# The split of the negated maxima in attention 0: two-input operations, in two parts

**Trace summary.** One profiled execution on the slowest core, in us unless ns is written; L12 is line 12 of the kernel. 1 busy time (PEld: TensorE's weight loads), 2 busy tenths in 40 slices (PEclk: granted clock), 3 DMA queues, 4 the chain that ended last, 5 costly groups with the idle time before them and its releaser, 6 DMA issues. The chain is left out here.

```text
span 897.1 us, 17153 instructions
## 1 busy us (share of the span) xinstructions
PE 753.0 (84%) x5738; PEld 510.2 (57%) x5738; DVE 633.3 (71%) x1423; ACT 540.4 (60%) x1195; POOL 389.8 (43%) x484
## 2 busy tenths in 40 slices
PE   4368989889889879578999999759999866999996
PEld 3223323333333322477889999637777655878884
DVE  3076876887886772668777776247888866888985
ACT  0215655665666555466888888448888644555553
POOL 3543543344432300105221000079999653777674
PEclk9999976997997795789999999979999887999999
DMA  5465533443343200300000000000000070365430
GB/s 137 59 82 79 80 56 53 61 68 57 62 65 58 37 4 1 114 21 1 1 1 2 1 2 1 1 2 2 2 1 2 1 192 3 108 169 134 118 106 24
DMA packets 81178, 44.19 MB, mean 49 GB/s; under 512 B 7121, under 2 KB 79298, under 8 KB 80962
## 3 DMA queue, kind: packets, MB, share of 16 engines
q1 hardware_dynamic: 81090, 43.07, 23.8%
HBM read 27.83 MB, written 2.25 MB: 34 GB/s over the span
## 5 line engine op out<-in xcount | busy, mean ns | idle before, releaser
L597 DVE TENSOR_REDUCE att_negmax<-att_p_max 128x2 f32<-128x512 f32 x256 | 172.0, 689 | 75.2 <-PE att_p_max L481 71.5
L682 ACT ACTIVATE att_probs<-att_p_sT 128x1024 f32<-128x1024 f32 x128 | 130.9, 1025 | 80.8 <-PE att_p_sT L487 80.1
L481 PE MATMUL att_p_max<-att0p_QK 48*128 48x256 bf16 x512 | 112.3, 315 | 45.6 <-DVE att_negmax L597 30.6
L2057 POOL TENSOR_TENSOR moe_z_lo<-moe_z,moe_z_hi 128x512 fp32r<-128x512 f32 x64 | 96.8, 1523 | 55.2 <-ACT moe_z_hi L2010 54.4
L487 PE MATMUL att_p_sT<-att0p_QK 51*128 51x256 bf16 x512 | 111.2, 313 | 0.0
L481 PEld LDWEIGHTS att_p_max<-att0p_QK 48*128 48x128 bf16 x512 | 29.8, 98 | 134.9 <-DVE att_negmax L597 76.5
L509 PE MATMUL att_p_o<-att_probs,att0p_V 128*32 128x256 f32 x1024 | 100.2, 471 | 0.2 <-ACT att_probs L682 0.2
L948 POOL TENSOR_TENSOR ffn0s_rstd<-ffn0s_var_eps,top_minus_half 128x2 f32<-128x2 f32 x16 | 11.7, 734 | 193.8 <-DVE ffn0s_var_eps L935 193.8
L902 PE MATMUL ffn0s_p_h<-ffn0s_u_hi,top_ffn_all 128*128 128x256 f32 x256 | 69.5, 305 | 17.3 <-DVE ffn0s_u_lo L1163 16.9
L1163 DVE TENSOR_TENSOR ffn0s_g_lo<-ffn0s_g,ffn0s_g_hi 128x512 fp32r<-128x512 f32 x64 | 49.6, 790 | 42.4 <-ACT ffn0s_g_hi L1107 41.0
L2048 DVE TENSOR_TENSOR moe_z<-moe_act_u,top_ffn_all 128x512 f32<-128x512 f32 x64 | 73.7, 1152 | 2.2
(11 more groups left out here) (250 smaller groups left out, 2004.3 us busy)
## 6 DMA issues: line engine op xcount, KB each, us to landing
top_ffn_all<-combine SPq DMA_DIRECT2D x32, 512.0 KB, 6.8
att0p_QK<-att_parts SPq DMA_DIRECT2D x192, 64.0 KB
top_X<-in_L_attn_x SPq DMA_DIRECT2D x4, 512.0 KB, 6.9
att_raw<-in_L_ffn_h_w SPq DMA_DIRECT2D x8, 256.0 KB, 3.9
out_x<-top_X SPq DMA_DIRECT2D x8, 256.0 KB, 2.3
top_wo_all<-gates SPq DMA_DIRECT2D x4, 256.0 KB
top_gbo_all<-gates SPq DMA_DIRECT2D x4, 256.0 KB
top_wo_all<-gates SPq DMA_DIRECT2D x1, 1024.0 KB, 6.2
```

Of the source, the lines that this page charges most:

```text
L481: mm = pe.matmul(bank(at)[:, i, :], QK[r][rows, g, 0, i * P:(i + 1) * P], QK[r][rows, g, 1, :], start=True, stop=True)
L597: dve.tensor_reduce(negmax[:, :, w, g], bank(at)[:], AX.X, ALU.max, negate=True).then_inc(drained, 1)
L682: act.activation(probs[g % 2][:, t % 2], p_sT[t % 2][:], ACT.Exp).then_inc(exped, 1)
L2057: pool.tensor_tensor(z_lo[e % RING][:], z[e % RING][:], z_hi[e % RING][:].bitcast(F32), ALU.subtract).then_inc(z_lo_ready, 1)
```

**Timings so far.**

- time, median of 3 (lowest to highest): 894.76 us (894.66 to 895.77)
- the profiled execution: its time, its span: 898.87 us, 897.1 us
- busy, TensorE / VectorE / ScalarE / GpSimd: 753.0 / 633.3 / 540.4 / 389.8 us
- mean granted TensorE clock, of full speed: 0.914
- maxima reductions (L597), 256: 172.0 us, 689 ns each; VectorE idle before them 75.2 us
- exponentials (L682), 128: 130.9 us, 1025 ns each
- first splits to last: 59.5 us to 332.2 us of the span

**Reference program.**

```python
h = _layernorm(x, axis=-1) * (1 + ca) + sa
q = (h @ Wq + bq).reshape(B, S, H, Dh)
latent = h @ Wl + bl
k = (latent @ Wk + bk).reshape(B, S, H, Dh)
v = (latent @ Wv + bv).reshape(B, S, H, Dh)
scores = jnp.einsum('bihd,bjhd->bhij', q, k) * SCALE
attn = jax.nn.softmax(scores, axis=-1)
out = jnp.einsum('bhij,bjhd->bihd', attn, v).reshape(B, S, D)
x = x + ga * (out @ Wo + bo)
...
```

**Change tried.** The two one-input copies of the split become two-input operations (the maximum of a tensor with itself), and the four operations are issued in two pairs: the first at slot 0, ahead of the first maximum of the next batch, the second at slot 1, behind it. The waits between them stay.

```diff
--- before.py
+++ after.py
@@ -44,7 +44,7 @@
 PES = {"back": 1, "max_turn": 3, "out": 5, "ln": 6, "q": 9, "k": 10, "v": 13, "O": 14,
        "pv_s": {14: (0, 0), 15: (0, 1)}, "pv_t": {2: (1, 0), 3: (1, 1), 6: (2, 0), 7: (2, 1), 10: (3, 0), 11: (3, 1)}}
 SCORES = 8
-DVE = {"negmax": 0, "out": 5, "stats": 6, "O": 14}
+DVE = {"negmax": 0, "negrest": 1, "out": 5, "stats": 6, "O": 14}
 ACTS = {"OTn": 1, "maxT": 1, "hT": 6, "qk": 10, "parts": 10, "OT": 10, "v": 12}
 GATES = 4
 
@@ -596,17 +596,19 @@
             dve.wait_ge(filled, at + 1)
             dve.tensor_reduce(negmax[:, :, w, g], bank(at)[:], AX.X, ALU.max, negate=True).then_inc(drained, 1)
 
-        def neg_chain(eng, b):
-
-            eng.wait_ge(drained, RING["max", b, TILES - 1] + 1)
-            at_least(eng, max_turned, b)
-            eng.tensor_copy(negparts[:, :, :, 0, :], negmax[:]).then_inc(neg_step, 1)
-            eng.wait_ge(neg_step, 3 * b + 1)
-            eng.tensor_tensor(negrest[:], negmax[:], negparts[:, :, :, 0, :], ALU.subtract).then_inc(neg_step, 1)
-            eng.wait_ge(neg_step, 3 * b + 2)
-            eng.tensor_copy(negparts[:, :, :, 1, :], negrest[:]).then_inc(neg_step, 1)
-            eng.wait_ge(neg_step, 3 * b + 3)
-            eng.tensor_tensor(negparts[:, :, :, 2, :], negrest[:], negparts[:, :, :, 1, :], ALU.subtract
+        def dve_neg_first(dve, b):
+
+            dve.wait_ge(drained, RING["max", b, TILES - 1] + 1)
+            at_least(dve, max_turned, b)
+            dve.tensor_tensor(negparts[:, :, :, 0, :], negmax[:], negmax[:], ALU.max).then_inc(neg_step, 1)
+            dve.wait_ge(neg_step, 3 * b + 1)
+            dve.tensor_tensor(negrest[:], negmax[:], negparts[:, :, :, 0, :], ALU.subtract).then_inc(neg_step, 1)
+
+        def dve_neg_rest(dve, b):
+            dve.wait_ge(neg_step, 3 * b + 2)
+            dve.tensor_tensor(negparts[:, :, :, 1, :], negrest[:], negrest[:], ALU.max).then_inc(neg_step, 1)
+            dve.wait_ge(neg_step, 3 * b + 3)
+            dve.tensor_tensor(negparts[:, :, :, 2, :], negrest[:], negparts[:, :, :, 1, :], ALU.subtract
                               ).then_inc(neg_ready, 1)
 
         def dve_normalise_O(dve, b):
@@ -633,7 +635,9 @@
             f, m, s, t, y = n, n - 2, n - 3, n - 4, n - 5
             for slot in range(TILES):
                 if slot == DVE["negmax"] and batch_valid(s):
-                    neg_chain(dve, s)
+                    dve_neg_first(dve, s)
+                if slot == DVE["negrest"] and batch_valid(s):
+                    dve_neg_rest(dve, s)
                 if slot == DVE["out"] and batch_valid(y):
                     dve_add(dve, y)
                 if slot == DVE["O"] and batch_valid(t):
```

**Predicted.** TensorE was taken to set the pace when fed, its one large hole following the split; 894.8 less 17 us for shorter splits and 20 us for the clock made 858, put at 860 us, between 847 and 879.

**After the run.** Faster: a run takes 3.8% less time than it did.

| | before | changed |
|---|---|---|
| time, median (lowest to highest) | 895.26 us (894.66 to 901.6) | 863.59 us (857.26 to 865.84) |
| the profiled execution: its time, its span | 898.87 us, 897.1 us | 865.84 us, 864.0 us |
| busy, TensorE / VectorE / ScalarE / GpSimd | 753.0 / 633.3 / 540.4 / 389.8 us | 732.8 / 626.1 / 539.9 / 388.8 us |
| mean granted TensorE clock | 0.914 | 0.938 |
| VectorE idle before the maxima reductions | 75.2 us | 47.0 us |

The ratio is 0.9619, 95% interval 0.9551 to 0.9688: 3.8% faster.

The account below looks back on a forecast made before the run.

Parts of the forecast that it names:

- The bound: Between two splits: TensorE sets the pace when fed, busy 14.08 of 15.10 us; one large hole, 1.83 us, follows the split.
- So I expect all four to take 0.19: In the split: each of the four small VectorE operations takes 0.19 us, some 0.85 us with their starts.
- the half of the change that I gave 1.1 us a split: Two-input operations in place of the split's casts: all four take 0.19 us, which takes off 1.1 us.
- the half that I gave 0.4 us a split: Only two operations ahead of the first maximum behind the split: TensorE resumes 0.4 us earlier still.
- The sum: Whole kernel: 894.8 less 17 us for shorter splits and 20 us for the clock, 858, put at 860 us.
- The clock's term: Stretches between splits: about 28 us hang on TensorE's low clock and odd work; three quarters, 20 us, come back.
- The loss elsewhere: Place not named: clock lost elsewhere, for which the forecast was put at 860 us instead of 858.
- The rival: Low clock has another cause, moves to fed stretches and stages behind, returning all: 896 us; chance of slower 0.02.

**Why the prediction held in its sum and missed a step.**

The time was forecast at 860 us, between 847 and 879, and measured at 863.59, from 895.26 (ratio 0.9619, interval 0.9551 to 0.9688). The main cause: behind most splits of the maxima (the four small VectorE operations that part them into bfloat16) TensorE stood idle for 1.83 us, because these operations waited for GpSimd's preparation of weights, and the idleness often brought TensorE's clock down to its lower level too. The change puts one maximum, which doesn't wait for GpSimd, between the halves of the split, and the hole is 0.57 us. In the profiled executions that is worth some 13 us by itself and some 24 us through the clock, less 4 us lost behind the stage.

- **The bound was read rightly.** The forecast said that TensorE sets the pace when fed and that its one large hole follows the split. With the hole shorter, the stretches between two splits went from 16.2 us, or more at a low clock, to 15.1, with TensorE busy for 14.1 of them.
- **The step that failed: "So I expect all four to take 0.19".** The forecast took the one-input casts for what waits for GpSimd and two-input operations for free of it, from a single two-input operation that seemed to run beside GpSimd. It had in truth started in the gap between two GpSimd operations, 0.01 us ahead of the second. The same trace held the counterexample: at another split a two-input subtraction took 0.66 us instead of 0.19 and ended with a GpSimd operation. And the 15.1 us stretch that the forecast took as the price of the casts began with casts of 0.18 us, because GpSimd's work had ended before them. The two-input operations waited just the same: 0.39 and 0.53 us in the changed kernel. With the two-input operations alone, in one piece, the kernel took 894.08 us, ratio 0.9985 (0.9928 to 1.0042), and the second one took 1.14 us where the cast took 1.13. With the order alone and the old casts it took 864.79 us, ratio 0.9627 (0.9536 to 0.9718), the changed kernel's time within the spread. So the half of the change that I gave 1.1 us a split gives nothing that can be measured, and the half that I gave 0.4 us a split gives all of it. The Trainium skill states the rule, in "SBUF — State Buffer", section "Who interferes with whom": a VectorE instruction with two SBUF inputs contends with a GpSimd instruction that reads SBUF, as one in a two-port mode does, while a reduction doesn't on this chip. The traces agree: 1.14 us beside GpSimd and 0.18 to 0.19 without it for the small operations, 0.69 us either way for the reduction, which here reads PSUM.
- **The sum was nearly right through errors that offset, which is luck.** For a contended split the forecast took 1.1 us for the kind of operation and 0.4 for the order, to a stretch of 14.7 us and a hole of 0.3. Measured were 16.2 to 15.1 us and a hole of 0.57: 1.1 us, all by the order. Over the stage the shorter chain gave about 13 us where 17 were forecast, and the clock about 24 where 20 were: 36.8 us together against 37.
- **The clock's term was the larger and was sized a little low.** The forecast put 28 us down to the clock and expected 20 back; the traces show 26.2 and about 24. With the hole filled by superfluous products and all waits left as they were, the kernel took 872.27 us, ratio 0.9738 (0.9634 to 0.9842), no stretch from the third split to the last was at the lower clock, and this part of the stage got shorter by 26.2 of its 237.1 us. The changed kernel keeps only one stretch with a low clock in this stage, 18.3 us at 0.81, behind a hole of 1.25 us.
- **The loss elsewhere.** The forecast set aside 2 us for clock lost in later stages. From the last split to the end the profiled execution takes 3.7 us longer, at a mean clock of 0.91 against 0.93. No code there was changed; the same part took between 560.8 and 569.3 us in the profiled executions of six kernels, and 566.0, 0.4 us longer than before, with the order alone. I made no run that isolates why.
- **The rival did not come.** The strongest way not to be faster was a low clock that has another cause and merely moves. The run with the filled hole rules it out for these stretches of attention 0; in the later stages a little of it may have happened.

That GpSimd is what the split waited for was shown from its own side too: with only the weights' preparation moved elsewhere in GpSimd's order, casts and their place untouched, the kernel took 871.09 us, ratio 0.9709 (0.9618 to 0.98), and at most splits the second cast took 0.18 us and the hole was 0.98.

**What to carry to other kernels.**

When a small operation looks stretched, lay the other engine's rows beside it and compare ends and starts, for several occurrences: an operation that begins in a gap between two others is no evidence that its kind doesn't wait, and here the same trace had one of that kind that did. Where a short dependent chain on VectorE can be held up by GpSimd, put work that doesn't contend, such as a reduction from PSUM that TensorE waits for, ahead of the part that does. And price a hole on TensorE at both the idle time and the clock behind it: here the second was about twice the first.

**What the runs showed of the hardware.**

- A VectorE operation of 32 elements per partition took 0.18 to 0.19 us alone and, in the splits shown, up to 1.14 us while a GpSimd operation with SBUF operands ran, with one input (cast) or two, the same tensor twice or two tensors, and ended 0.03 to 0.06 us behind it. GpSimd's own operation lengthened little: 1.27 us clear of a split, 1.30 to 1.32 beside one.
- TensorE's clock fell behind holes of 1.8 us in some splits and not in others of the same kernel (stretches of 16.23 and 20.16 us with the same products). With holes of 0.98 or 0.57 us the stretches shown above kept 1.00. In attention 0 of the changed kernel it fell once, behind a hole of 1.25 us. The length of the hole didn't tell how long the clock stayed low: behind the hole at the third split the mean clock of the stretch was 0.90 after 1.55 us (kernel before), 0.81 after 1.25 (changed), 0.68 after 1.23 (order alone) and 0.57 after 1.56 (GpSimd's work moved), and two stretches of the last kernel kept 1.00 behind holes of 2.25 and 2.29 us.
- Added work made the kernel faster: products that filled the hole raised TensorE's busy time in a stretch at full clock from 14.04 to 15.89 us, and the kernel was faster by 2.6% (ratio 0.9738, 0.9634 to 0.9842).
